# Macaron block on eight cores: clearing of the value buffer split in two, turns of q and k and half of a mask copy placed ahead, warm products of the rank stage redistributed

## The edit

Four things change. (1) Of the four clearing instructions for `v_set`, two stay in front of the `ht` copy; the other two and the write of the ones column move to the end of ScalarE's part of `ffn(0)`. (2) TensorE turns q and k before the last block of mask strip 2 and all of strip 3, not in the middle of strip 3; ScalarE copies the second half of the gathered mask rows after two of its four masked-key copies, not after all four. (3) The warm products ahead of the last comparison fall from three to one; two are added behind the count in both FFNs, and two behind a weight copy in `ffn(1)`. (4) The reciprocal root row is made by a transpose in place of a product with the identity.

```diff
-WARM_RANKS = (2, 1, 1, 1, 1, 1, 4, 3)
+WARM_RANKS = (2, 1, 1, 1, 1, 1, 4, 1)
@@ ScalarE, ffn(f), under f == 0
-                    for n in range(HB):
-                        last = A.activation(cells[:, T * n:T * n + T], ones_set[:], ACT.Copy, scale=0.0)
-                    last.then_inc(v_set_clear, 1)
-                    ac.wait_ge(v_set_clear, 1)
-                    A.activation(v_set[:, :, :, HD].rearrange("p n h -> p (n h)"), ones_set[:, 0:NB * H], ACT.Copy).then_inc(v_set_clear, 1)
+                    for n in range(2):
+                        A.activation(cells[:, T * n:T * n + T], ones_set[:], ACT.Copy, scale=0.0)
@@
                 for h in range(H - HG, H):
+                    if h == H - HG // 2:
+                        rows_copied(1)
                     last = A.activation(ktm[:, h], kt[:], ACT.Copy, scale=headmask[:, h:h + 1])
                 last.then_inc(ktm_ready_a, 1)
-                rows_copied(1)
@@ end of ffn(f), under f == 0
                     A.activation(early_exp[:], ln1[:, 0:1], ACT.Exp)
+                    for n in range(2, HB):
+                        last = A.activation(cells[:, T * n:T * n + T], ones_set[:], ACT.Copy, scale=0.0)
+                    last.then_inc(v_set_clear, 1)
+                    ac.wait_ge(v_set_clear, 1)
+                    A.activation(v_set[:, :, :, HD].rearrange("p n h -> p (n h)"), ones_set[:, 0:NB * H], ACT.Copy).then_inc(v_set_clear, 1)
@@ TensorE, ranks()
                             weight_copy(range(HB, NB))
+                            keep_warm(2, 7)
                             weight_rows(1, 1, 0)
@@
                     last.then_inc(rank_ps, 1)
+                keep_warm(2, 7)
@@
-                mask_rows(2, range(MB))
-                mask_rows(3, first[:2])
+                mask_rows(2, first)
                 pe.wait_ge(qk_ready, f + 1)
                 M.transpose(bank(2, 0, D), qk[:, D:2 * D], ident[:]).then_inc(kt_ps, 1)
                 M.transpose(bank(6, D, 2 * D), qk[:, 0:D], ident[:]).then_inc(qt_ps, 1)
-                mask_rows(3, range(2, MB))
+                mask_rows(2, end)
+                mask_rows(3, range(MB))
@@
-                mm(bank(TURNED[4], 0, 128), rs[:, 1:2].to_broadcast([128, 128]), ident[:]).then_inc(rs_row_ps, 1)
+                M.transpose(bank(TURNED[4], 0, 128), rs[:, 1:2].to_broadcast([128, 128]), ident[:]).then_inc(rs_row_ps, 1)
```

## The computation

```python
x = x + 0.5 * ffn(layernorm(x))
x = x + attn(layernorm(x))          # causal, 16 heads of 8, rotary
x = x + 0.5 * ffn(layernorm(x))

def ffn(x, ...):                    # k = 0.125 * tokens, kc = k - 1
    weights = (x @ router_w)[..., 0] + router_b[0]
    topv, topi = top_k(weights, k); thr = topv[:, -1]
    sel_idx = sort(topi[:, :kc])
    x_sel, w_sel, m_sel = x[sel_idx], weights[sel_idx], mask[sel_idx, sel_idx]
    q, kk, v = rope(rmsnorm(x_sel, ln1) @ wq), rope(... @ wk), ... @ wv
    x1 = x_sel + softmax(q @ kk.T / sqrt(hd) + m_sel) @ v @ wo
    x2 = x1 + gelu(rmsnorm(x1, ln2) @ w1) @ w2
    out = zeros.at[sel_idx].set(x2 * w_sel)
    return out + x * (1 - (weights > thr))
```

## The kernel as it stood

| | value |
|---|---|
| time, median of 3 runs | 225.18 us (225.1 to 225.2) |
| the profiled execution: its time | 224.55 us |
| span of its slowest core, core 2 | 222.8 us, mean granted clock 0.992 |
| spans of cores 0, 5, 4, 7 | 222.1, 222.4, 221.9, 221.7 us, clocks 1.000, 0.998, 0.992, 0.998 |
| spans of cores 1, 3, 6 | 220.6 us each, clocks 0.998, 0.998, 1.000 |
| busy on core 2 | PE 92%, DVE 75%, ACT 67%, PE weight load 55%, POOL 36% |

### One profiled run, no edit

How to read it: one execution, slowest core, us unless ns; L and a number is a source line. 1 busy time by engine, 2 the same in 40 slices (tenths; PEclk the granted TensorE clock), 3 DMA queues, 4 the chain that set the end, 5 groups by cost and what they waited for, 6 DMA issues and landing times.

```text
span 222.8 us, 5306 instructions; the slowest of 8 cores (220.6 to 222.8 us)
## 1 busy us (share of the span) xinstructions
PE 205.5 (92%) x1802; PEld 122.4 (55%) x1824; DVE 167.6 (75%) x595; ACT 149.9 (67%) x357; POOL 79.7 (36%) x191
## 2 busy tenths in 40 slices
PE   6888899889989999999999999999999998898985
PEld 2457867746745444335443443454546565596773
DVE  5986695399799699998799688978651388856941
ACT  6687497448655766585597578858799843515961
POOL 4773571066694235105401411133154332025010
PEclk9999999999999999999999999999999999879999
DMA  4879999101453132030131000010000000000000
GB/s 105 256 238 232 181 179 180 30 0 51 128 190 103 44 97 57 8 102 3 54 117 46 1 6 0 8 52 4 1 4 4 3 0 0 3 0 3 3 0 24
DMA packets 9973, 14.01 MB, mean 63 GB/s; under 512 B 2153, under 2 KB 7914, under 8 KB 9690
## 3 DMA queue, kind: packets, MB, share of 16 engines
q1 hardware_dynamic: 9946, 13.68, 24.0%
HBM read 8.20 MB, written 1.70 MB: 44 GB/s over the span
## 4 chain that ended last, share of the span: by engine, by line
PE 39%; issue 8%; DVE 4%; POOL 4%; ACT 2%; POOLq 0%; DVEq 0%; ACTq 0%
PE psum L1253 26%; PE psum L1657 11%; DVE parts_cmp L770 2%; ACT shared L1190 1%; POOL rstd L589 1%; POOL shared L689 1%; PE psum L1674 1%; POOL shared L621 1%; POOL base L627 0%; DVE stats L986 0%; POOL parts_cmp L689 0%; DVE rope_c L964 0%; POOL base L628 0%; DVE xa L980 0%; PE psum L1267 0%
## 5 line engine op out<-in xcount | busy, mean ns | idle before, releaser
L947 DVE CUSTOM_DVE_ANT_0 hidden<-psum,diagmask 128x128 bf16<-128x128 f32 (+7 forms) x128 | 89.2, 754 | 14.2 <-PE psum L1253 8.8
L1190 ACT ACTIVATE shared<-psum 128x512 f32<-128x512 f32 x108 | 57.9, 614 | 8.3 <-PE psum L1253 6.6
L1253 PE MATMUL psum<-k,q 128*128 128x512 bf16 (+3 forms) x185 | 47.2, 325 | 2.0 <-issue 1.0
L1253 PE MATMUL psum<-q,k 128*128 128x512 bf16 (+3 forms) x182 | 44.8, 325 | 0.5 <-DMA q<-shift 0.3
L1253 PEld LDWEIGHTS psum<-q,k 128*128 128x128 bf16 x192 | 16.7, 97 | 21.9 <-ACT shared L1190 7.3
L1657 PE MATMUL psum<-shared,v 128*32 128x256 f32 (+1 forms) x480 | 28.4, 362 | 0.2 <-ACT rope_c L1213 0.2
L1253 PEld LDWEIGHTS psum<-k,q 128*128 128x128 bf16 x192 | 15.6, 97 | 18.5 <-DVE mx L947 7.1
L689 POOL TENSOR_SCALAR_AFFINE_SELECT shared<-shared 128x512 f32<-128x512 f32 x24 | 15.0, 638 | 29.3 <-ACT shared L1190 21.9
L1253 PE MATMUL psum<-ones 128*128 128x512 bf16 x75 | 21.4, 403 | 2.2 <-DVE ones L889 2.1
L1190 ACT ACTIVATE parts_cmp<-psum 128x512 f32<-128x512 f32 x36 | 19.7, 604 | 0.2
L1657 PEld LDWEIGHTS psum<-shared,v 128*32 128x32 f32 x480 | 13.2, 109 | 11.1 <-issue 3.5
(11 more groups left out here) (240 smaller groups left out, 362.5 us busy)
## 6 DMA issues: line engine op xcount, KB each, us to landing
k<-qk_parts SPq DMA_DIRECT2D x21, 96.0 KB
q<-qk_parts SPq DMA_DIRECT2D x21, 96.0 KB
q<-q_rest SPq DMA_DIRECT2D x1, 1792.0 KB
k<-k_rest SPq DMA_DIRECT2D x1, 1792.0 KB
qk_parts<-parts_cmp SPq DMA_DIRECT2D x12, 128.0 KB, 2.3
masks<-in_masks SPq DMA_DIRECT2D x1, 1024.0 KB, 8.5
rope_c<-in_rope SPq DMA_DIRECT2D x1, 1024.0 KB, 11.2
xa<-in_x SPq DMA_DIRECT2D x2, 256.0 KB, 3.6
```

What stands on the lines that cost most here:

```text
L947: V.tensor_tensor_reduce(out=junk_v[:, x % 3, 0:n], in0=psum[:, first_bank:first_bank + (n + 511) // 512].rearrange("p a c -> p (a c)")[:, ...
L1190: A.activation(kept(e)[:, n * m:n * m + n, 0:512 // n], bank(BANK_OF["st", e, m][0]).rearrange("p (j q) -> p j q", j=n), ACT.Exp, scale=SC ...
L1253: return M.matmul(out, w, m, start=start, stop=stop)
```

## Expected

Both FFNs were taken as serial chains of engines, the attention as bound by TensorE. Gains of 1.1 + 1.1 + 0.35 + 0.2 = 2.75 us, less about 0.35, gave 2.4 us: 222.8 us, between 221.4 and 224.3.

## Timing with the edit

Run time went down by 1.3%.

| | before | after |
|---|---|---|
| time, median of 7 runs each | 225.18 us | 221.67 us |
| ratio, 95% interval | | 0.987 (0.9837 to 0.9902) |
| profiled execution: time, span of its slowest core | 224.55, 222.8 us (core 2) | 221.31, 219.6 us (core 3) |
| median span of a core, over all runs compared | 221.3 us (264 spans) | 218.4 us (48 spans) |

The kernel became 1.3% faster, 2.9 us by the ratio. Executions in which a whole die ran at a lower clock (240.07 and 241.58 us) are left out of the ratio and of the spans; the two medians of seven runs differ by 3.5 us, but 2.9 us is what the ratio and the median span both give. The median span is used beside the time: the time is that of the slowest of eight cores, and it hides small differences.

The account below looks back on a forecast made before the run.

Parts of the forecast that it names:

- Clearing: First FFN: with two clears, ScalarE copies the turned tokens earlier, 1.1 us counted after VectorE's small steps; moved clears free.
- Turns: Both FFNs: TensorE turns q and k ahead of three mask products, 0.55 us each; earlier mask copy lets mask columns keep up.
- Small terms: Fewer warm products before the last count, 0.15 us in first FFN, nearly nothing in second; root row transpose, 0.1 us each.
- Clock: Second FFN's gather, 3.57 us on core 2 at reduced clock: added warm products may prevent that, 0.2 us counted.
- bound of 0.4 us: Most that avoiding the second FFN's slow gather is worth: core 5, without so deep a loss, ended only 0.4 us earlier.
- way to a slower end: Fewer warm products lower the clock, 1.4 us or more per FFN gather; attention swallows first FFN's gain: 226.3 us; slower 0.06.
- Loss in the attention: Attention between the FFNs: its fixed order may swallow about 0.35 us of the gain.

## Afterwards

### Why the prediction was right, and where it missed

Forecast were 222.8 us and a gain of 2.4 us; measured were 221.67 us and, by the ratio, a gain of 2.9 us (2.2 to 3.7).

**Main cause.** Two waits on the serial path of the chosen tokens were taken away: ScalarE's clears ahead of its copy of the turned tokens, in the first FFN, and TensorE's mask products ahead of the turns of q and k, in both. The first shortened the stretch from the gathered tokens to the rotary turn by 1.05 us (2.94 to 1.89), the second that from the rotary turn to the copy of the selected mask by 0.64 us in each FFN (5.09 to 4.45). Alone in the old kernel the split clearing gave 1.3 us on the median core and a ratio of 0.995 (0.9926 to 0.9975); the turns with the mask copy gave 1.6 us and 0.9927 (0.9891 to 0.9962). With the clearing put back the changed kernel took 223.11 us, 1.4 us more, and the way from the last comparison to the rotary turn grew by as much, from 5.36 to 6.73 us.

**Clearing: right, its deduction in part luck.** The forecast was 1.1 us: on core 2 ScalarE's copy came 1.33 us after the turn of the tokens had ended, and it took some 0.2 us off for VectorE's own small steps ahead of the rotary turn. The steps grew by 0.04 us only: from ScalarE's copy to the rotary turn it took 1.12 us before and 1.16 us after. On core 2 the stretch of the kernel before was 3.15 us, 1.27 us longer than the one after. The median core gained less because it had less to lose, 1.12 us between turn and copy. How long a core waited there hung on when ScalarE got to its clears, which GpSimd's angles held up by nothing on one core and by 0.81 us on another; so the stretch went from 2.70 to 3.68 us before, and is 1.88 or 1.89 us on all cores after. The two clears that were moved to the end of the first FFN were forecast to be free, and they are: ScalarE waits 0.75 us after them for GpSimd's next result.

**Turns: right, one reason wrong.** With q and k turned ahead of three mask products, 0.55 us in each FFN were forecast, and 0.64 came. That is about the time of the three mask products that now stand behind the turns, which held TensorE for 0.67 us (200.37 to 201.04 us on core 2). The forecast named ScalarE's earlier copy of the gathered mask rows as what lets the mask columns keep up. With that copy back behind the four masked keys the stretch stayed at 4.45 us and the kernel took 221.57 us: the reordering on TensorE alone does it.

**Small terms: right in size, one for a part only.** One warm product in place of three ahead of the last comparison shortened VectorE's wait for the ranks from 0.72 to 0.49 us in the first FFN, and left 0.84 us in the second; 0.15 and nothing were forecast. In the first FFN the three warm products still held TensorE when the last comparison was done (done at 15.17 us, counted from 15.47); in the second they had ended in time (191.81 and 191.86), so there was nothing to gain. Of the 0.23 us some 0.17 reached the rotary turn in the changed kernel: 5.36 us from the last comparison, and 5.53 with the old warm products put back. In the old kernel none did, as the four clears still held the turned tokens (6.37 to 6.49 us from the last comparison with the new ones, 6.31 to 6.49 with the old, on cores where ScalarE had not been held up by GpSimd); so this term hangs on the split of the clearing. The row of reciprocal roots took two passes of 0.49 us in all by the product, and one of 0.32 us as a transpose; x1 to hn became shorter by 0.17 and 0.16 us, where 0.1 was forecast. No run changed that row alone, but the stretch is 1.95 us in the first FFN of all four profiled kernels with the product and 1.78 in the four with the transpose. The Trainium skill, "TensorE: Matmul & The Clock Gate", Part 4, gives some 275 ns for a bf16 transpose of 128x128 in one kernel's context; the turns of q and k here, in f32, are shown with 0.27 to 0.30 us, which is near it.

**Clock: missed.** The forecast counted 0.2 us for the gather of the second FFN, which the added warm products might keep at full clock. No run shows that they do. In the profiles of the four kernels with the new warm products 4 of 32 cores had a gather of 3.5 to 3.9 us in the second FFN in place of 2.20; in those of the four kernels with the old ones, also 4 of 32. By the mean clock of a core (0.993 or less goes with a slow gather in every profile) it was 54 of 240 core spans with the new ones, and 70 of 416 with the old ones. Given to the old kernel alone, the new warm products left the time at a ratio of 0.9997 (0.9973 to 1.0021); taken out of the changed kernel they left it at 221.42 us. So the two slow gathers in the profile before, and none in the one after, say nothing of the warm products. The forecast's bound of 0.4 us, taken from core 5, was a misreading too: that core ended late because its attention took 142.57 us where the median is 141.11. Of the 33 executions of the kernel before beside the experiments, the 4 in which no core's mean clock was as low as 0.993 took 223.9 us, the other 29 took 224.7 us (medians). The way to a slower end did not come either: in no profile was a gather of the first FFN slow. Its 226.3 us doesn't follow from the terms given: 1.4 us in each FFN, less some 0.65 us that the second gains, would make 227.3.

**Loss in the attention: missed.** The forecast took off 0.35 us for what the attention might swallow. Its length was 141.11 us before and 141.44 after in one profile each, but 141.0 to 141.3 in the six other kernels, whether the first FFN was shortened or not; the split clearing alone gave 141.00. The differences of the stretches add up to 2.8 us and the median core ended 2.9 us sooner, so no loss is seen.

In sum, the loss and the clock term were both wrong and in part balanced each other, which is luck: together they made the forecast 0.15 us too small. The turns gave 0.18 us more than forecast and the small terms 0.13 us more, the clearing 0.05 us less. The rest of the distance to 2.9 us is less than the measurement tells.

### What to carry to other kernels

Look on the serial path for an engine that is busy with work which nobody needs yet when the path's next item is ready: the gap between the producer's end and the consumer's start in the timeline is the gain, if the item behind it is not held by something else. Move such work to where the same engine waits anyway, and check that the gap there is long enough. A part of a change that goes with it (the mask copy, the warm products) has to be tried by itself, and in both kernels: here neither of the two gave anything that the time shows, and the warm products' small gain ahead of the ranks reached the rotary turn only where the clears were out of the way. Where the time is that of the slowest of eight cores, compare the stretches between the same instructions: here most repeat to 0.01 us from core to core. The median core tells some 0.3 us; a gain of 0.2 us at the ranks it didn't show.

### What the runs showed of the hardware

The clock of TensorE falls on some cores in just this gather, although TensorE was hardly idle ahead of it; what ties the fall to this place isn't shown. In the changed kernel with the clearing put back, TensorE was busy for 3.03 of the 3.50 us ahead of it, in short counts and warm products, and the granted clock was 1.00 there, 0.57 on average in the 4 us of the gather (0.50 from 193.1 to 196.3 us) and 1.00 behind. The 16 products took 3.80 us in place of 2.20, which is near half speed, 1.2 of 2.4 GHz. The Trainium skill, "TensorE: Matmul & The Clock Gate", Part 1, gives 1.2 and 2.4 GHz as the two states that one sees, which agrees with the granted clocks of 0.50 and 1.00 here; the ratio of the gather's times is 1.7. This costs 1.5 to 1.7 us on the core, and as the slowest core counts, it often sets the time: in the kernel before a core with a mean clock of 0.993 or less, which goes with such a gather in every profile, was the slowest one in 29 of 33 runs. What lets the clock fall on one core and not on the next stays open; two warm products more or less on either side didn't change it.

The attention differs by up to 1.9 us between cores that do the same work, in the kernel before too. All of it arises in one stretch some 24 to 34 us after the first FFN, where TensorE waits for keys, queries and shifts that come back from DRAM. In the profile after, the wait for the first shift was 1.03 us on core 3 and 0.30 us on core 0, whose attentions took 142.62 and 140.98 us; behind this stretch all cores keep their distance to 0.03 us. The wait explains part of the spread; what makes the transfers differ wasn't tried.
